# The q/k normalisation of an attention kernel moved from VectorE to GpSimd, and behind the attention half

### What does this kernel compute?

```python
def layernorm(x, g=1, b=0):                       # over the last axis
    mu, var = mean(x), var(x)
    return (x - mu) * rsqrt(var + 1e-5) * g + b

qkv = x @ W_qkv + b_qkv                           # [2048, 3072], 16 heads of 64
q = layernorm(q, q_gamma, q_beta)                 # per head, over its 64 channels
k = layernorm(k, k_gamma, k_beta)
scores = q @ k.T / 8                              # row attends to the last 512 columns
x = layernorm(x + softmax(masked(scores)) @ v @ W_out + b_out)
xq = round(rmsnorm(x) * s) / s                    # s = 127 / max|.| of the row
x = layernorm(x + xq @ (w_int8 * weight_scale).T + bias)
```

### What does the change do?

The four operations that apply the normalisation are issued on GpSimd, for q and for k, and in program order they stand behind the attention half that they stood ahead of. The readers of `n_q` and `n_k` wait for GpSimd's semaphore. Because GpSimd now reads `zzb`, VectorE waits, before each copy into `zzb`, for the GpSimd chain that last read it: the copy for k waits for the q chain of the same round, the copy for q for the k chain of the round before.

```diff
-        def seg_stats(t, half, bigap, vPE_mm, eps):
+        def seg_stats(t, half, bigap, vPE_mm, eps, pl_wait):
...
             W("vector", "sPE", vPE_mm)
+            W("vector", "sPL", pl_wait)
             vDV_cp = INC("vector", "sDV", lambda e, b=bigap: e.tensor_copy(
                 out=zzb.ap(), in_=b))
...
-                mu, rs, vAC_rsq, vDV_cpq = seg_stats(t, 0, big1.ap(),
-                                                     vPE_qkv_q[t], 1e-5)
+                mu, rs, vAC_rsq, vDV_cpq = seg_stats(
+                    t, 0, big1.ap(), vPE_qkv_q[t], 1e-5,
+                    vPL_kap.get(t - 1, 0))
...
-                    NCH, [("sDV", vDV_nq[tm1])], "q")
+                    NCH, [("sPL", vPL_qap[tm1])], "q")
...
+
+            if 0 <= a < NT:
+                attn_half(a, 0)
+
             if t < NT:
-                W("vector", "sAC", vAC_rsq)
-                W("vector", "sPE", vPE_qtr_d.get(t - 1, 0))
+                W("gpsimd", "sAC", vAC_rsq)
+                W("gpsimd", "sPE", vPE_qtr_d.get(t - 1, 0))
+                W("gpsimd", "sDV", vDV_reps)
...
-                OP("vector", lambda e, mu_b=mu_b, zz3=zz3, nq3=nq3:
+                OP("gpsimd", lambda e, mu_b=mu_b, zz3=zz3, nq3=nq3:
                    e.tensor_tensor(out=nq3, in0=zz3, in1=mu_b,
                                    op=ALU.subtract))
-                OP("vector", lambda e, rs_b=rs_b, nq3=nq3:
+                OP("gpsimd", lambda e, rs_b=rs_b, nq3=nq3:
                    e.tensor_tensor(out=nq3, in0=nq3, in1=rs_b, op=ALU.mult))
-                W("vector", "sDV", vDV_reps)
-                OP("vector", lambda e: e.tensor_mul(
+                OP("gpsimd", lambda e: e.tensor_mul(
                     n_q.ap(), n_q.ap(), reps["gq"].ap()))
-                vDV_nq[t] = INC("vector", "sDV", lambda e: e.tensor_add(
+                vPL_qap[t] = INC("gpsimd", "sPL", lambda e: e.tensor_add(
                     n_q.ap(), n_q.ap(), reps["bq"].ap()))
-
-            if 0 <= a < NT:
-                attn_half(a, 0)
...
-                mu2, rs2, vAC_rsk, vDV_cpk = seg_stats(t, 1, big1.ap(),
-                                                       vPE_qkv_k[t], 1e-5)
+                mu2, rs2, vAC_rsk, vDV_cpk = seg_stats(
+                    t, 1, big1.ap(), vPE_qkv_k[t], 1e-5, vPL_qap.get(t, 0))
```

More of the change, by code:

```diff
@@ L309, in build_nc @@
         vS_xres, vPE_xtr_d, vAC_out_d, vPL_h1_d, sO_d = {}, {}, {}, {}, {}
-        vDV_h0_d, vAC_y0_d = {}, {}
+        vDV_h0_d, vAC_y0_d, vPL_qap, vPL_kap = {}, {}, {}, {}
         vPE_qtr_d, vPE_ktr_d, vDV_nq, vDV_nk = {}, {}, {}, {}
@@ L769, in build_nc @@
                     lambda c: n_k.ap()[:, c * 128:(c + 1) * 128], NCH,
-                    [("sDV", vDV_nk[tm1])], "k")
+                    [("sPL", vPL_kap[tm1])], "k")
                 vPE_ktr_d[tm1] = vPE_ktr
@@ L780, in build_nc @@
                 G["ptev"] = ("sDV", vlast)
+            if 0 <= a < NT:
+                attn_half(a, 1)
             if t < NT:
-                W("vector", "sAC", vAC_rsk)
-                W("vector", "sPE", vPE_ktr_d.get(t - 1, 0))
+                W("gpsimd", "sAC", vAC_rsk)
+                W("gpsimd", "sPE", vPE_ktr_d.get(t - 1, 0))
                 zz3 = zzb.ap().rearrange("p (s u) -> p s u", u=64)
@@ L789, in build_nc @@
                     [128, 16, 64])
-                OP("vector", lambda e, mu2_b=mu2_b, zz3=zz3, nk3=nk3:
+                OP("gpsimd", lambda e, mu2_b=mu2_b, zz3=zz3, nk3=nk3:
                    e.tensor_tensor(out=nk3, in0=zz3, in1=mu2_b,
                                    op=ALU.subtract))
-                OP("vector", lambda e, rs2_b=rs2_b, nk3=nk3:
+                OP("gpsimd", lambda e, rs2_b=rs2_b, nk3=nk3:
                    e.tensor_tensor(out=nk3, in0=nk3, in1=rs2_b, op=ALU.mult))
-                OP("vector", lambda e: e.tensor_mul(
+                OP("gpsimd", lambda e: e.tensor_mul(
                     n_k.ap(), n_k.ap(), reps["gk"].ap()))
-                vDV_nk[t] = INC("vector", "sDV", lambda e: e.tensor_add(
+                vPL_kap[t] = INC("gpsimd", "sPL", lambda e: e.tensor_add(
                     n_k.ap(), n_k.ap(), reps["bk"].ap()))
-            if 0 <= a < NT:
-                attn_half(a, 1)
             drain_chain()
```

### Where does the old version spend its time?

How to read it: one execution, slowest core, us unless ns; L and a number is a source line. 1 busy time by engine, 2 the same in 40 slices (tenths; PEclk the granted TensorE clock), 3 DMA queues, 4 the chain that set the end, 5 groups by cost and what they waited for, 6 DMA issues and landing times.

```text
span 1843.1 us, 20887 instructions; the slowest of 8 cores (1838.0 to 1843.1 us)
## 1 busy us (share of the span) xinstructions
PE 843.4 (46%) x5096; PEld 424.6 (23%) x5096; DVE 1016.4 (55%) x2001; ACT 404.8 (22%) x849; POOL 340.9 (18%) x281
## 2 busy tenths in 40 slices
PE   0135445353454636345463635536363554544621
PEld 0012212121222313122232323223131212332300
DVE  2126554645648374664837466472846648465455
ACT  0001122222212122221212223121222312232211
POOL 0000011111212122221212213021221302332200
PEclk9997666666575756657575665757656575656665
DMA  9420000000100001010000101001010000000000
GB/s 155 94 70 6 1 7 6 12 6 1 29 1 18 12 1 30 1 29 1 12 19 1 30 1 30 1 1 30 1 29 1 24 1 1 24 24 1 24 11 23
DMA packets 11806, 35.09 MB, mean 19 GB/s; under 512 B 1322, under 2 KB 1450, under 8 KB 11690
## 3 DMA queue, kind: packets, MB, share of 16 engines
q0 software_dynamic: 4480, 12.59, 4.4%
q1 hardware_dynamic: 7210, 21.17, 3.3%
HBM read 37.97 MB, written 8.39 MB: 25 GB/s over the span
## 4 chain that ended last, share of the span: by engine, by line
DVE 46%; PE 26%; issue 11%; ACT 7%; DMA 3%; DVEq 2%; another core or an unknown queue 2%; POOL 1%; ACTq 0%; SPq 0%; POOLq 0%
PE big L331 8%; PE big L819 5%; DVE probsT L196 4%; PE ptp L186 3%; PE big L849 3%; PE avp L476 2%; DMA rci<-w 2%; DVE fence L172 2%; DVE zzb L349 2%; DVE lar L547 2%; DVE arena L359 2%; DVE negC L437 2%; ACT probs L444 2%; DVEq L48 2%; DVE arena L351 2%
## 5 line engine op out<-in xcount | busy, mean ns | idle before, releaser
L450 POOL TENSOR_TENSOR probs<-probs,mask4s 128x640 bf16<-128x640 bf16 (+4 forms) x256 | 328.0, 1281 | 1239.1 <-ACT probs L444 1228.3
L186 PE MATMUL ptp<-idents,probs 128*128 128x128 bf16 x1120 | 159.8, 301 | 446.3 <-DVE probsT L196 281.2
L331 PE MATMUL big<-wqkvb,xfm 128*128 128x512 bf16 x768 | 219.2, 450 | 56.0 <-DVE vtm L713 33.0
L186 PEld LDWEIGHTS ptp<-idents,probs 128*128 128x128 bf16 x1120 | 100.1, 129 | 533.1 <-issue 532.6
L196 DVE COPY probsT<-ptp 128x640 bf16<-128x640 bf16 (+4 forms) x256 | 115.2, 450 | 72.4 <-PE ptp L186 49.7
L444 ACT ACTIVATE probs<-big,negC 128x640 bf16<-128x640 f32 (+4 forms) x128 | 93.1, 728 | 239.0 <-DVE fence L172 225.5
L476 PE MATMUL avp<-vtm,probsT 128*128 128x65 bf16 x1120 | 106.6, 241 | 59.3 <-ACT araw L489 29.5
L444 ACT ACTIVATE probs<-scp,negC 128x640 bf16<-128x640 f32 (+4 forms) x128 | 93.1, 727 | 160.7 <-DVE fence L172 123.6
L331 PEld LDWEIGHTS big<-wqkvb,xfm 128*128 128x128 bf16 x768 | 83.7, 113 | 180.0 <-issue 126.9
L819 PE MATMUL big<-woutb,afm 128*128 128x512 bf16 x256 | 90.9, 518 | 64.6 <-DVE afm L196 64.6
L476 PEld LDWEIGHTS avp<-vtm,probsT 128*128 128x128 bf16 x1120 | 76.6, 125 | 92.7 <-issue 90.8
(11 more groups left out here) (119 smaller groups left out, 1251.6 us busy)
## 6 DMA issues: line engine op xcount, KB each, us to landing
xres<-x SPq DMA_DIRECT2D x16, 512.0 KB, 4.6
out<-x1b SPq DMA_DIRECT2D x16, 512.0 KB, 2.9
wqkvb<-wqkv POOLq DMA_DIRECT2D x1, 6144.0 KB, 43.4
rci<-w SPq DMA_DIRECT2D x16, 256.0 KB, 2.8
xbf<-x POOLq DMA_DIRECT2D x16, 256.0 KB, 4.2
woutb<-wout POOLq DMA_DIRECT2D x1, 2048.0 KB, 55.2
mask4s<-mask SPq DMA_DIRECT2D x1, 160.0 KB
idents<-ident SPq DMA_DIRECT2D x1, 32.0 KB
```

Of the source, the lines that this page charges most:

```text
L186: fn = lambda e, src=src, c=c: e.transpose(ptb[:, c * 128:(c + 1) * 128], src, ident.ap())
L331: OP("tensor", lambda e, l=lhs, r=rhs, ps=ps, kk=kk: e.matmul(ps, l, r, start=(kk == 0), stop=False))
L450: e.tensor_mul(pb[:, 0:w], pb[:, 0:w], mask4.ap()[:, moff:moff + w]))
```

### What were the times without the change?

| of the profiled execution | value |
|---|---|
| its own time | 1844.9 us |
| span of its slowest core | 1843.1 us |
| spans of the 8 cores | 1838.0 to 1843.1 us |
| mean granted TensorE clock | 0.663 to 0.666 of full speed |
| VectorE (DVE) busy | 1016.4 us (55%) |
| TensorE (PE) busy | 843.4 us (46%) |
| ScalarE (ACT) busy | 404.8 us (22%) |
| GpSimd (POOL) busy | 340.9 us (18%) |
| chain that ended last | DVE 46%, PE 26%, issue 11%, ACT 7%, POOL 1% |

### Did it help?

Slower: a run takes 2.7% more time than it did.

The kernel after takes 1896.16 us (median of 9 runs), the kernel before 1845.19 us (median of 8): a ratio of 1.0267, 95% interval 1.025 to 1.0284, slower by about 51 us. The spans of the profiled execution lie between 1879.9 and 1892.4 us, where they were 1838.0 to 1843.1.

A forecast was written before the change was run, and what follows sets the result against it. VectorE's program order was taken to bound the kernel where the change acts. -17 us over 14 rounds, some 5 given back in rounds 0 and 1 and perhaps 5 by slowed GpSimd, left about -7: 1838 us, between 1812 and 1878.

The forecast's parts named there:

- behind head 15, under the projections: In each round, the k chain's four operations on GpSimd were expected to be hidden there; no cost was given.
- give back some 5 us: Rounds 0 and 1 have no heads to hide GpSimd behind and were to lose some 5 us of the gain.
- The q side: Between VectorE's qfm copy and head 0's row maximum: without the four operations, the maximum comes 4.7 us earlier.
- The k side: From the last mask of heads 0 to 7 to head 8's maximum: 15.5 us instead of 12.0, losing 3.5.
- The cost of a GpSimd operation: For the moved operations: about 2.0 ns a column, 2.2 us for 1024; four with gaps about 9.2 us.
- The sum for a round with attention: Per round, in the 14 rounds that have both sides: -4.7 + 3.5 = -1.2 us, together -17 us.
- some slowing of GpSimd beside VectorE: GpSimd operations running beside VectorE, like a 1.97 us mask that usually takes 1.44, may give back 5 us.
- The strongest way to the other side: GpSimd chains slower: four operations 12.5 us, k side loses 6.8, a round 2.1, time 1880 us; no separate chance.

### Why was the prediction wrong?

The prediction said 1838 us, no change that can be told from noise; it was 1896.16, and outside its range of 1812 to 1878.

**The main cause: the load of x is issued by GpSimd, in order, and the k chain was put in front of it.** The prediction held that the k chain (the four operations that normalise k) would run on GpSimd behind head 15, under the projections, and be hidden. It named what the chain runs under, and not what stands behind it on GpSimd. In a round with attention it was hidden: the load of x behind it went out 10.8 us before PE came to its transposes, and takes 4.2 us. In rounds 0 and 1 there is no attention to run under: the load of tile 2 went out at 167.84 us instead of 125.89, PE's transposes of it waited, and behind them, in PE's order, the v projection of tile 1, which was long there. PE sat idle for 30.74 and 28.62 us, of which some 19 and 20 were lost (an estimate from the trace; for the rest it would have waited for VectorE's copy of k in any case). With the load issued ahead of the chains and everything else as after, the kernel took 1847.5 us instead of 1896.16, though VectorE still waited 142 us for GpSimd's work on q. With the chains of rounds 0 and 1 alone back on VectorE it took 1851.14 us. And the kernel before with nothing moved, its load held back until VectorE's k chain had ended, took 1867.61 us: the order alone costs 22 us there, where the chain of round 0 ends at about 160 us. On GpSimd, behind the longer q chain, it ends at 167.3, and the v projection waits so much longer: this is the rest of the loss, and it too is gone when the load is issued first.

**The term that was mis-sized: rounds 0 and 1 "give back some 5 us".** They cost 40.2 us, and with round 2 46.4: VectorE's copy of q to zzb came at 238.79 us instead of 198.56 in round 2, and at 307.07 instead of 260.64 in round 3. The whole loss is 51. I had priced there only the longer chains and not followed the loop that they close: copy of q, q chain, copy of k, k chain, load, transposes, v wave, q wave, copy of q. In the kernel before, the load wasn't in that loop.

**The q side was right.** Predicted: head 0's row maximum 4.7 us earlier, since the q chain no longer stands ahead of it on VectorE. Measured: 0.11 us behind the copy of the transposed q (qfm) instead of 4.76, so 4.65.

**The k side was nearly right.** Predicted: four GpSimd operations in about 9.2 us, head 8's maximum 15.5 us behind the last mask multiply of heads 0 to 7 instead of 12.0, a loss of 3.5. Measured: the q chain ran from 1052.57 to 1061.82, 9.25 us, and the maximum came at 15.74 us, a loss of 3.7. The cost of a GpSimd operation, drawn from the slope of its mask multiplies (2.0 ns a column, 2.2 us for 1024), came out a little high: 2.11 us with two bf16 inputs and 1.90 with the f32 statistics. Undisturbed, the four of the q side take 8.46 us, as they do in rounds 0 to 3. That the later sum is 9.25 is in part luck: the first operation was held up by VectorE and took 2.70 us.

**The sum for a round with attention was a little too good.** Predicted -1.2 us; from round 5 to 14 a round went from 107.45 to 107.81 us. The parts that were predicted make -0.9. On the other side stands VectorE's product of the attention output (araw) and the reciprocal sums, which now runs beside GpSimd's k chain and takes 2.02 us on average instead of 1.23; VectorE's next copy for the output projection follows it directly, so the 0.8 us are on that path. The prediction did allow for some slowing of GpSimd beside VectorE and for none of VectorE beside GpSimd, though the trace of before shows both at the same spot: beside the mask multiply of 1.97 us, VectorE took 2.23 us for an addition of a width that took 1.23 just ahead of it. Timeline of VectorE in the kernel before:

```profile
1004.84 1.23 DVE L643 TENSOR_TENSOR hb<-hb,fbrep 128x1024 f32<-128x1024 f32 x1
1006.17 2.23 DVE L645 TENSOR_TENSOR hb<-hb,x1b 128x1024 f32<-128x1024 f32 x1
```

The other 0.5 us a round I have not traced.

**The strongest way to the other side was the wrong one.** It was that GpSimd would read the broadcast f32 statistics more slowly, or be slowed throughout, so that four operations take 12.5 us. Those that read the statistics take 1.90 us, less than the 2.11 with two bf16 inputs, and of the four on the q side only one was slowed; together they took 9.25. The 1880 us that it gave lies nearer to the result than the forecast does, for a reason that is not its own.

**The largest wait was not the loss.** VectorE's 141.9 us of waiting, for GpSimd's q chain before it may copy k to zzb, catch the eye in the page after. They are paid back by the chains that left VectorE: in rounds 5 to 14, 3.73 us more from the q copy to the k copy, 3.37 less from there to the next q copy. With the wait taken away (the k copy written to n_k) the kernel comes to 1813.79 us, 1.7% below before, with the slow first rounds still in it.

### What carries over to other kernels?

Before work is put on an engine, list what that engine does behind it, its DMA issues above all: an engine with idle time that also issues the loads is not free. Follow the new order through the first rounds by themselves, where the work that hides it in the steady state is not there yet. And when a change leaves the time of a steady round as it was, lay the rounds of both traces side by side before the largest new wait is blamed.

### What did the runs show of the hardware?

VectorE and GpSimd held each other up, operation by operation. Timeline of the kernel after, behind head 15:

```profile
1091.19 2.12 POOL L802 TENSOR_TENSOR n_k<-n_k,gkrep 128x1024 bf16<-128x1024 bf16 x1
1092.28 2.10 DVE L521 TENSOR_TENSOR attn<-araw,rcp 128x1024 bf16<-128x1024 bf16 x1
1093.45 2.91 POOL L804 TENSOR_TENSOR n_k<-n_k,bkrep 128x1024 bf16<-128x1024 bf16 x1
```

VectorE's operation, 1.23 us in every round of the kernel before, begins 1.03 us before GpSimd's ends and takes 0.87 us longer; it ends at 1094.38, and GpSimd's next, begun in between, takes 2.91 us instead of 2.11. The cost doesn't go by size. In the kernel with the k copy written to n_k, VectorE's k statistics run beside GpSimd's q chain: there an operation on 16 columns that takes 0.17 us alone took 2.00 beside a GpSimd operation of 2.11 and ended 0.04 us behind its end, while a VectorE reduction over 1024 columns kept its 1.22 us beside the same chain. The Trainium skill states such a rule in "SBUF — State Buffer", section "Who interferes with whom": the two engines share one pair of ports under an exclusive lock; a VectorE operation with two SBUF inputs contends for it with a GpSimd operation that reads SBUF, some fast modes of one-input operations contend too, and there whoever issues first has the pair for the whole instruction while the other is blocked; a reduction does not contend on this chip. By that rule, the trace agrees for the product with two inputs and for the reduction, and the end that falls 0.04 us behind GpSimd's fits a blocked operation; no run here looks at the ports themselves.
